# Mixing layers: value products in the wait chain, features of a head pair as two 64-row products, new steps over the head loop

**Trace summary.** One profiled execution on the slowest core, in us unless ns is written; L12 is line 12 of the kernel. 1 busy time (PEld: TensorE's weight loads), 2 busy tenths in 40 slices (PEclk: granted clock), 3 DMA queues, 4 the chain that ended last, 5 costly groups with the idle time before them and its releaser, 6 DMA issues.

```text
span 1189.7 us, 15507 instructions
## 1 busy us (share of the span) xinstructions
PE 1064.6 (89%) x5833; PEld 771.0 (65%) x5833; DVE 686.0 (58%) x1292; ACT 568.0 (48%) x893; POOL 279.2 (23%) x237
## 2 busy tenths in 40 slices
PE   3998998799999989989999977779999888999894
PEld 2964556689879546579888855558998643444341
DVE  7545677767764457575435288768434662434244
ACT  2354644533424536445333479965432112766462
POOL 6103000044433445545420034320000050000004
PEclk9998998899999989999999999999999789999897
DMA  8986000113333111112325643331420764759935
GB/s 246 241 245 244 37 1 20 52 38 73 75 79 92 37 2 2 3 37 72 73 72 156 154 120 85 86 81 53 156 72 1 296 221 147 241 183 355 364 95 156
DMA packets 97480, 141.65 MB, mean 119 GB/s; under 512 B 47379, under 2 KB 47501, under 8 KB 96783
## 3 DMA queue, kind: packets, MB, share of 16 engines
q1 hardware_dynamic: 38798, 84.03, 20.6%
q0 software_dynamic: 49568, 40.52, 15.4%
q10 hardware_dynamic: 9042, 16.13, 4.4%
HBM read 111.57 MB, written 28.88 MB: 118 GB/s over the span
## 4 chain that ended last, share of the span: by engine, by line
PE 66%; DVE 13%; ACT 11%; issue 5%; DMA 2%; POOL 1%; SPq 1%; ACTq 1%; POOLq 0%; DVEq 0%
PE bank L486 18%; PE bank L748 14%; PE bank L551 5%; PE bank L848 5%; PE bank L475 5%; PE bank L557 3%; PE bank L575 3%; PE bank L862 2%; ACT EXPB L1264 2%; PE bank L775 2%; PE bank L598 1%; DMA EWS<-in_L_ffn_expert_w_dram 1%; PE bank L811 1%; ACT TRB L1277 1%; DVE st L1453 1%
## 5 line engine op out<-in xcount | busy, mean ns | idle before, releaser
L1028 POOL DMA_INDIRECT pair_table<-ATTRS,idx x80 | 168.5, 2106 | 315.8 <-DMA pair_table<-ATTRS,idx 190.4
L486 PE MATMUL bank<-YHIGH,WHIGH 128*128 128x314 f32 (+1 forms) x576 | 182.1, 316 | 12.4 <-DVE YLOW L1475 5.5
L486 PE MATMUL bank<-YHIGH,WLOW 128*128 128x314 f32 (+1 forms) x576 | 178.7, 310 | 0.0
L486 PE MATMUL bank<-YLOW,WHIGH 128*128 128x314 f32 (+1 forms) x576 | 178.7, 310 | 0.0
L486 PEld LDWEIGHTS bank<-YHIGH,WHIGH 128*128 128x128 f32 x576 | 111.3, 193 | 16.8 <-issue 11.8
L486 PEld LDWEIGHTS bank<-YLOW,WHIGH 128*128 128x128 f32 x576 | 111.0, 193 | 0.2
L486 PEld LDWEIGHTS bank<-YHIGH,WLOW 128*128 128x128 f32 x576 | 110.8, 192 | 0.0
L1301 ACT ACTIVATE ARENA<-bank,COLS 128x314 f32<-128x314 f32 (+1 forms) x96 | 49.8, 523 | 120.5 <-PE bank L486 120.4
L848 PE MATMUL bank<-EWS,ZB 128*64 x288 | 99.8, 490 | 2.1 <-ACT EW1B L1374 1.3
L748 PE MATMUL bank<-WHIGH,HTHIGH 128*125 128x512 f32 x240 | 96.0, 400 | 0.0
L748 PE MATMUL bank<-WHIGH,HTLOW 128*125 128x512 f32 x240 | 95.3, 397 | 0.0
(11 more groups left out here) (336 smaller groups left out, 2224.8 us busy)
## 6 DMA issues: line engine op xcount, KB each, us to landing
EWS<-in_L_ffn_expert_w_dram SPq DMA_DIRECT2D x16, 1536.0 KB, 13.5
W<-in_L_mix_W_dram SPq DMA_DIRECT2D x16, 1024.0 KB, 5.4
EWS<-in_L_ffn_expert_w_dram SPq DMA_DIRECT2D x16, 768.0 KB, 14.9
pair_table<-zero POOLq DMA_DIRECT2D x5, 2441.4 KB, 45.0
ARENA<-pair_table POOLq DMA_DIRECT2D x5, 2187.5 KB, 11.4
W<-in_L_gnn_W_dram SPq DMA_DIRECT2D x8, 1024.0 KB, 5.3
YT<-turn_rows ACTq DMA_DIRECT2D x34, 194.0 KB, 5.1
slot_in<-zero POOLq DMA_DIRECT2D x18, 256.0 KB, 4.0
```

The source lines that it names most:

```text
L486: ins = pe.matmul(b[:, 0:n], Wp[:, w, k, m * 128:(m + 1) * 128], X[:, k, n0:n0 + n], start=(k == 0 and i == 0), stop=(k == KD - 1 and i == 2))
L1028: pool.indirect_dma_start(out=pair_table[:, :], out_offset=bass.IndirectOffsetOnAxis(ap=idx[:, j:j + 1], axis=0), in_=VC[:, j, :], in_offs ...
```

**Starting point.**

| what | value |
|---|---|
| time, median of 3 runs | 1191.43 us (1191.42 to 1192.22) |
| the profiled execution's own time | 1191.45 us |
| its span | 1189.7 us, granted clock 0.962 of full |
| TensorE (PE) busy | 1064.6 us, 89% |
| VectorE (DVE) busy | 686.0 us, 58% |
| ScalarE (ACT) busy | 568.0 us, 48% |
| chain that ended last, PE's share | 66% |
| of it, line 551 (features) | 5% |

**Reference program.**

```python
def softmax_kernel(data, proj, is_query, eps=0.0001):
    data_dash = einsum('bhnd,md->bhnm', data * normalizer, proj)       # proj: 256 x 64
    diag = sum(data ** 2, axis=-1, keepdims=True) * 0.5 * normalizer ** 2
    if is_query: m = max(data_dash, axis=-1, keepdims=True)
    else:        m = max(data_dash, axis=(-2, -1), keepdims=True)
    return ratio * (exp(data_dash - diag - m) + eps)
qp, kp = softmax_kernel(q, proj[i], True), softmax_kernel(k, proj[i], False)
d_inv = 1.0 / einsum('bhnm,bhm->bhn', qp, kp.sum(axis=2))
ctx = einsum('bhnm,bhnd->bhmd', kp, v)
o = einsum('bhmd,bhnm,bhn->bhnd', ctx, qp, d_inv)
x = x + o @ Wo[i] + bo[i]
```

**Patch.** The value products, which stood ahead of the key features, are issued between the small steps of the chain. The features of a head pair are two products of 64 rows and 256 columns, one from each half of the rows, into two banks; a bank holds two tiles of one head (the last group one tile). The square sums go to four strips of 32 output partitions, one accumulation each, issued in turn. The squares are taken piece by piece as queries and keys come. In the loop, even and odd heads have different orders. VectorE's and ScalarE's orders follow.

```diff
--- before.py
+++ after.py
+TILE_GROUPS = ((0, 2), (2, 4), (4, 5))
...
-        DGT = OCOL[0:H, :, :]
...
+        DGT = EXPB[0:H, 0:2 * N].rearrange("p (s n) -> p s n", s=2)
...
-                chunk_ready(c0 + 2)
-                for t in range(T):
+                def values(t):
                     rows_product(("v", L, t), c0 + 2, t)
+
                 chunk_last[c0 + 2] = (RV, ("v", L, T - 1))
-
+                if L == GNN:
+                    chunk_ready(c0 + 2)
+                    for t in range(T):
+                        values(t)
                 if L != GNN:
                     ready(RA, ("k", L, KD - 1, 1))
                     ready(RV, ("q", L, KD - 1, 1))
 
-                    def features(tag, x, hp, t):
-
-                        b = bank_for(RA, (tag, L, hp, t))
-                        pe.matmul(b[0:P, :], x[:, hp, t * P:(t + 1) * P], PROJ[:, L % 2, :, :].rearrange("p c m -> p (c m)"),
-                                  start=True, stop=True).then_inc(act_filled, 1)
+                    def features(tag, x, hp, g):
+
+                        two = [bank_for(RA, (tag, L, hp, g, e)) for e in range(2)]
+                        t0, t1 = TILE_GROUPS[g]
+                        for t in range(t0, t1):
+                            for e in range(2):
+                                r0, m0 = DH * e, NF * (t - t0)
+                                ins = pe.matmul(two[e][0:P, m0:m0 + NF], x[r0:r0 + DH, hp, t * P:(t + 1) * P],
+                                                PROJ[r0:r0 + DH, L % 2, e, :], start=True, stop=True)
+                                if t == t1 - 1:
+                                    ins.then_inc(act_filled, 1)
...
                     for hp in range(H // 2):
-                        for t in range(T):
-                            features("kd", KT, hp, t)
-
-                    wait(squares_ready, 2 * L + 2)
-                    for q in range(2):
-                        for c in range(2):
+                        for g in range(3):
+                            features("kd", KT, hp, g)
+
+                    wait(squares_ready, 2 * KD * (L + 1))
+                    four = [(q, c, bank_for(RV, ("dgt", L, q, c))) for q in range(2) for c in range(2)]
+                    for k in range(KD):
+                        for g, (q, c, b) in enumerate(four):
                             n0, n1 = columns(c)
-                            b = bank_for(RV, ("dgt", L, q, c))
-                            for k in range(KD):
-                                ins = pe.matmul(b[0:H, 0:n1 - n0], halves[:, k, :], (SQQ, SQK)[q][:, k, n0:n1],
-                                                start=(k == 0), stop=(k == KD - 1))
-                            ins.then_inc(vec_filled, 1)
+                            ins = pe.matmul(b[32 * g:32 * g + H, 0:n1 - n0], halves[:, k, :], (SQQ, SQK)[q][:, k, n0:n1],
+                                            start=(k == 0), stop=(k == KD - 1), tile_position=(0, 32 * g))
+                            if k == KD - 1:
+                                ins.then_inc(vec_filled, 1)
+                    for g in range(2):
+                        features("qd", QT, 0, g)
 
                     b = bank_for(RV, ("kmax", L))
                     wait(kmax_part, H * L + H)
                     pe.transpose(b[0:H, 0:P], KM[:, :], ident[0:P, 0:P]).then_inc(vec_filled, 1)
-                    for t in range(2):
-                        features("qd", QT, 0, t)
+                    chunk_ready(c0 + 2)
+                    values(0)
                     b = bank_for(RV, ("kmax_all", L))
                     wait(kdiag_ready, L + 1)
                     pe.matmul(b[0:P, 0:H], ones[0:H, 0:P], KDIAG[:, :], start=True, stop=True).then_inc(vec_filled, 1)
@@ -613,12 +628,13 @@
                         for q in range(2):
                             ins = pe.transpose(b[0:P, (2 * t + q) * H:(2 * t + q + 1) * H], DGT[:, q, t * P:(t + 1) * P], ident[0:H, 0:H])
                     ins.then_inc(vec_filled, 1)
-                    for t in range(2, T):
-                        features("qd", QT, 0, t)
+                    values(1)
+                    values(2)
+                    features("qd", QT, 0, 2)
 
                     def queries_turned(h, i):
                         if h % 2 == 0:
-                            ready(RA, ("qd", L, h // 2, T - 1))
+                            ready(RA, ("qd", L, h // 2, 2, 1))
                         b = bank_for(RV, ("qt", L, h, i))
                         for blk in range(4 * i, min(4 * i + 4, 2 * T)):
                             mh, t = blk // T, blk % T
@@ -626,24 +642,35 @@
                                                QP[:, h % 2, t, mh * 128:(mh + 1) * 128], ident[0:P, 0:P])
                         ins.then_inc(vec_filled, 1)
 
+                    values(3)
+                    values(4)
                     for i in range(3):
                         queries_turned(0, i)
+                    ready(RV, ("v", L, T - 1))
                     for h in range(H):
 
                         wait(kp_ready, H * L + h + 1)
                         context(h)
-                        if h:
-                            attended_turned(h - 1)
-                        if h + 1 < H:
+                        if h % 2 == 0:
+                            if h:
+                                attended_turned(h - 1)
                             queries_turned(h + 1, 0)
-                        context_turned(h)
-                        if h + 1 < H:
+                            context_turned(h)
                             queries_turned(h + 1, 1)
                             queries_turned(h + 1, 2)
-                        attend(h)
-                        if h % 2 == 0 and h + 2 < H:
-                            for t in range(T):
-                                features("qd", QT, h // 2 + 1, t)
+                            attend(h)
+                            if h + 2 < H:
+                                features("qd", QT, h // 2 + 1, 0)
+                                features("qd", QT, h // 2 + 1, 1)
+                        else:
+                            if h + 1 < H:
+                                features("qd", QT, h // 2 + 1, 2)
+                            attended_turned(h - 1)
+                            context_turned(h)
+                            attend(h)
+                            if h + 1 < H:
+                                for i in range(3):
+                                    queries_turned(h + 1, i)
...
+                    if L != GNN:
+                        wait(vec_drained, RV.count(("q", L, m, 1)))
+                        nc.scalar.activation(SQQ[:, m, :], QT[:, m, :], ACT.Square).then_inc(squares_ready, 1)
+                        if m:
+                            wait(act_drained, RA.count(("k", L, m - 1, 1)))
+                            nc.scalar.activation(SQK[:, m - 1, :], KT[:, m - 1, :], ACT.Square).then_inc(squares_ready, 1)
...
-                    nc.scalar.activation(SQK, KT, ACT.Square).then_inc(squares_ready, 1)
-                    wait(vec_drained, RV.count(("q", L, KD - 1, 1)))
-                    nc.scalar.activation(SQQ, QT, ACT.Square).then_inc(squares_ready, 1)
-
+                    nc.scalar.activation(SQK[:, KD - 1, :], KT[:, KD - 1, :], ACT.Square).then_inc(squares_ready, 1)
                     for hp in range(H // 2):
-                        for t in range(T):
-                            b = fill_of(("kd", L, hp, t))
-                            nc.scalar.copy(KP[:, 2 * hp:2 * hp + 2, t, :], b[0:P, :].rearrange("p (c m) -> p c m", c=2)).then_inc(act_drained, 1)
+                        for g, (t0, t1) in enumerate(TILE_GROUPS):
+                            for e in range(2):
+                                b = fill_of(("kd", L, hp, g, e))
+                                nc.scalar.copy(KP[:, 2 * hp + e, t0:t1, :], b[0:P, 0:(t1 - t0) * NF].rearrange("p (t m) -> p t m", m=NF))\
+                                    .then_inc(act_drained, 1)
...
-                    q_exp(0)
+                    q_exp(0, 0)
+                    q_exp(0, 1)
                     k_exp(0)
-                    k_exp(1)
+                    q_exp(0, 2)
+                    for h in range(1, 4):
+                        k_exp(h)
                     for h in range(H):
                         for c in range(2):
                             n0, n1 = columns(c)
                             b = fill_of(("ocol", L, h, c))
                             nc.scalar.copy(OCOL[:, h % 2, n0:n1], b[0:DH + 1, 0:n1 - n0]).then_inc(act_drained, 1)
                         if h % 2 == 0 and h + 2 < H:
-                            q_exp(h // 2 + 1)
-                            k_exp(h + 2)
+                            for g in range(3):
+                                q_exp(h // 2 + 1, g)
+                        if h % 2 and h + 3 < H:
                             k_exp(h + 3)
```

(85 more changed lines are left out.)

**After the run.** The edit saved 1.2% of the run time.

The changed kernel takes 1174.76 us (median of 4 runs, 1173.76 to 1182.71) against 1191.83 us before; the ratio is 0.9879, 95% interval 0.9842 to 0.9917. It is faster, by 17 us or 1.2%, where 41 us were forecast.

What follows compares the result with a forecast made beforehand. TensorE was taken to set the pace, then wait, in both mixing layers. Front 18.4 us, clock 2.5 and loop 1 made 22 us per layer, 44 for two, taken as 41 for late edge data: 1150 us, range 1134 to 1170.

Steps and rivals of the forecast that it cites:

- Front: Layer 0, value products to first context: 53.4 us falls to 35 us, 18.4 less, with values moved into the chain.
- 15.7 were forecast: Key features at the front: ScalarE's copies and VectorE's maxima pace them, some 15.7 us until the last maximum.
- TensorE waits for ScalarE's copies: Key features: if 64-row products overlap, TensorE needs 9 us instead of 17.17, but ScalarE's copies, about 12 us, help pace it.
- Clock: Stretch around the chain, granted clock 0.66 before: with the gap filled the clock should hold, 2.5 us more gained.
- I count 1 us gained: Head loop, per layer: shorter feature steps save 6.4 us, reordering costs about 1.7 us in three pairs; 1 us gained counted.
- 1.7 us a pair: Head loop: three query copies and the 874 ns VectorE addition precede the next even head's context, about 1.7 us in three pairs.
- 0.43: Head loop: 15 of the 40 feature steps fall from 858 to about 430 ns, 6.4 us.
- late edge data: Layer 0: edge data arriving late may cost some of the 44 us gain, so 41 was taken.

**Why the forecast had the direction right and the size wrong.**

**The outcome.** The kernel became 17 us faster because the stretch from the key products to the first context (the front) fell from 53.4 us to 37.6 and 37.5 in the two mixing layers, and only 17, where 41 were forecast, because the loops over the heads gave back 12.7 us in layer 0 and 4.1 in layer 1. With the values put back ahead of the features the kernel took 1183.15 us and the front of layer 1 was 6.6 us longer; with each feature product over all 128 rows it took 1184.07 us and that front was 6.2 us longer. So both parts carry the gain. The four strips of the square sums (5.9 us by the trace) were not tried alone.

**Front: 35 us forecast, 37.5 measured.** The mechanism held; the size was 2.5 us short in each layer, 5 of the 24 us that are missing, most of it before the last key maximum (17.5 us into the front, where 15.7 were forecast). The two 64-row products do overlap (1.92 us for two groups, 3.45 with 128 rows: 1.8 times), the four strips too (8.52 to 2.63 us, 3.2 times). For a small dimension of at most 64 or at most 32 the Trainium skill, TensorEngine Tiling (Array Packing), section Theoretical Speedup, gives up to 2 and up to 4 times; the trace agrees. Behind the overlap TensorE waits for ScalarE's copies, as forecast: of the 3.33 us that the key features of a head pair take, 2.04 of the chain are copies and 1.15 TensorE's refill of the banks that they empty. The Trainium skill, TensorEngine Tiling (Array Packing), section PSUM Bottleneck, warns that after a speedup of 4 times the copies out of PSUM may become the bottleneck; here TensorE waits for them at 1.8 times. The values in the chain are worth 6.6 us.

**Clock: 2.5 us forecast.** It held where it was forecast: the stretch ahead of the first context runs at a granted clock of 1.00, where it had 0.66, and head 0's context takes 2.36 us instead of 4.53. But the clock fell at other places: behind the wait for GpSimd in layer 0 (0.53), and once late in the loop of layer 1 (0.59 from 465.0 to 469.2 us), where an attended product takes 4.01 us in place of 2.32, 1.7 us more, though TensorE had waited only 0.9 us just before it. Why it fell there stays open.

**Loop: "I count 1 us gained" per layer, and 4.1 us lost in layer 1. This step failed.** The forecast saw the query copies and the key addition ahead of the next context, at 1.7 us a pair, and the trace has 1.77. It left out what stands behind them on VectorE: the weight split of 2.28 us at the end of the odd heads, ahead of the next context copy (it stood there in heads 3 and 5 before the change and cost no time, a pair with it took 17.43 us and one without it 17.44; in head 1 it is new), and the wait of 0.9 us, 0.35 before, for the turned context in an odd head. In all TensorE waits 3.2 us a pair, where it waited 0.7. The features also came down less than forecast, to 0.51 us per tile (2.56 us for five) instead of 0.43. So a pair takes 18.97 us where it took 17.43. With the keys alone put ahead of the copies a pair took 18.53 us, since the split then held TensorE for 1.52 us a step later. With the keys ahead of the copies, the split in VectorE's idle time and the edge maxima later, a pair takes 16.77 us and the kernel 1153.85 us. It isn't the new order as such: with the old order and the short features a pair takes 20.0 us.

**Layer 0: late edge data, for which the forecast took off 3 us (44 to 41), cost 9.6. This term was too small.** The forecast didn't say where the edge data would come late. It is at the end of head 1: with a front that is 16 us shorter, VectorE reaches the subtraction of the edge maxima at about 114.6 us, and GpSimd takes them up at 122.15. Before, VectorE came 14 us after GpSimd had finished; the change used up that slack. With that subtraction alone put two heads later the kernel took 1165.20 us, 9.6 less, of which the trace has 8.2 us in this loop.

The forecast of 1150 us thus missed the wait for GpSimd (9.6 us less with the subtraction later) and VectorE's line in the loop (11.4 us less again with the keys and the weight split moved too); without the two the kernel is at 1153.85 us.

What stays open: why GpSimd delivers the maxima at times between 117.8 and 131.65 us in kernels that don't touch it. Its stream shows only that the zero fills ahead of the maxima start late. Busy DMA engines are not all of it: with the keys put ahead of the query copies the fills began at 115.35 us, though the DMA share had been 0.12 since 104 us.

**What to carry to other kernels.**

When a stretch is shortened, look up everything that was finished in time behind it, on engines that the change doesn't touch: the slack is part of the sum, and here one wait for GpSimd cost 9.6 us beside the 17 that were won. When TensorE's work in a loop shrinks, lay out the other engines' order per step: a job that was free (a 2.28 us weight split ahead of a copy that TensorE needs) comes onto the path when the steps ahead of it run later, and costs nothing in a gap of 2.5 us a few instructions on. Products in separate row halves or column strips overlapped well here, but TensorE then waited for the copies out of PSUM, and in a ring of four banks a third group of products stood for 2.5 us until the first banks were free.

**What the runs showed of the hardware.**

In f32, two 64-row products of 256 columns in separate banks took 1.92 us for two groups where 128-row products took 3.45, 1.8 times less; four strips of 8 columns took 2.63 us where they took 8.52 one after another, 3.2 times less. With the old order of the loop and the short features, after 2.5 us of idle, the granted clock was 0.58 over the next 3.9 us and the context product took 4.0 us in place of 2.32, so the wait of 2.5 us cost 4.2; in the changed kernel the same product took 2.37 us after waits of 1.77 us. But an attended product behind a wait of 0.9 us, in a loop with 3.2 us of waits a pair, also ran at 0.59 once. A reduction of 0.4 us on GpSimd came between 117.8 and 131.65 us in different kernels, behind the same zero fills.
